# The small half of the turned head outputs: its subtraction moves from GpSimd to VectorE, behind the row-sum reciprocals

## The edit

The subtraction `oT - oT_hi` of tile s - 5 leaves the GpSimd program. It is put into the VectorE program behind the reciprocal of the row sums of tile s - 4, with the same operands and the same semaphore for its end. It waits also for the Wo product of the tile before, which reads the same `oT_lo`; VectorE had no such wait behind the reciprocal.

```diff
@@ GpSimd, step(s)
                 if s:
                     hidden_lo(turned[0])
-                if tile_in(n5):
-                    pool.wait_ge(oT_hi_ok, n5 + 1)
-                    nc.gpsimd.tensor_tensor(oT_lo[:, :, :], oT[:, :, :], oT_hi[:, :, :].bitcast(F32), ALU.subtract).then_inc(oT_lo_ok, 1)
                 p = norm_pair(s)
                 if p is not None:
                     pool.wait_ge(h0_mv_ok, 2 * p + 2)
@@ VectorE, step(s)
                     dve.wait_ge(sum_ok, n4 + 1)
                     after(dve, inv_x_ok, n4)
                     nc.vector.reciprocal(row_inv[:, :], row_sum[:, :]).then_inc(inv_ok, 1)
+                if tile_in(n5):
+                    dve.wait_ge(oT_hi_ok, n5 + 1)
+                    after(dve, at_sum, n5)
+                    nc.vector.tensor_tensor(oT_lo[:, :, :], oT[:, :, :], oT_hi[:, :, :].bitcast(F32), ALU.subtract).then_inc(oT_lo_ok, 1)
                 if p is not None:
                     dve.wait_ge(h0_rstd_ok, p + 1)
                     after(dve, xn_turned, p)
```

## The program it belongs to

```python
attn = jax.nn.softmax(scores, axis=-1)                      # 64 clips, 16 heads, 62 x 62
out = jnp.einsum('bhqk,bhkd->bhqd', attn, vh)
out = out.transpose(0, 2, 1, 3).reshape(B, S, D_MODEL)      # 256 columns
h = h + out @ Wo
h = h + ffn(layernorm(h))                                   # four experts, 256 -> 1024 -> 256
```

## Baseline

| what | before |
| --- | --- |
| time, median of three runs | 1132.96 us |
| profiled execution: own time / span | 1135.17 us / 1133.0 us |
| PE busy | 1065.4 us, 94% |
| DVE (VectorE) busy | 630.5 us, 56% |
| ACT (ScalarE) busy | 626.5 us, 55% |
| POOL (GpSimd) busy | 299.1 us, 26% |
| chain that ended last | PE 78%, DVE 8%, POOL 6%, ACT 4%, issue 3% |
| of it, `POOL oT_lo L525` | 1% |

### Its profile

One profiled execution on the slowest core, in us unless ns is written; L12 is line 12 of the kernel. 1 busy time (PEld: TensorE's weight loads), 2 busy tenths in 40 slices (PEclk: granted clock), 3 DMA queues, 4 the chain that ended last, 5 costly groups with the idle time before them and its releaser, 6 DMA issues.

```text
span 1133.0 us, 22258 instructions
## 1 busy us (share of the span) xinstructions
PE 1065.4 (94%) x8920; PEld 989.9 (87%) x8920; DVE 630.5 (56%) x1311; ACT 626.5 (55%) x1303; POOL 299.1 (26%) x353
## 2 busy tenths in 40 slices
PE   4978689999999999789999999999999999999997
PEld 4867689999999998689989999999999999999997
DVE  2545558777777778667665323324555465334333
ACT  3454567777767666666665554444444444444443
POOL 3565544555555543442221000100000000000000
PEclk9998889999999999899999999999999999999999
DMA  5202100111111002121101111122111211113211
GB/s 174 77 19 74 37 13 26 37 38 38 37 38 37 19 20 97 52 100 31 37 21 36 55 44 65 37 111 72 37 36 37 73 36 37 55 55 86 78 55 36
DMA packets 29370, 58.50 MB, mean 52 GB/s; under 512 B 3410, under 2 KB 19540, under 8 KB 28244
## 3 DMA queue, kind: packets, MB, share of 16 engines
q1 hardware_dynamic: 29268, 57.09, 15.6%
HBM read 44.89 MB, written 12.19 MB: 50 GB/s over the span
## 4 chain that ended last, share of the span: by engine, by line
PE 78%; DVE 8%; POOL 6%; ACT 4%; issue 3%; DMA 0%; SPq 0%; ACTq 0%; DVEq 0%; POOLq 0%
PE psum L992 24%; PE psum L993 23%; PE psum L994 23%; PE psum L1101 2%; DVE probs L916 2%; DVE row_max L910 1%; PE psum L1138 1%; POOL probs L516 1%; DVE fh_lo L795 1%; POOL oT_lo L525 1%; POOL we_lo L494 1%; PE psum L1111 1%; PE psum L1169 1%; POOL x_lo L470 1%; POOL we_lo L489 1%
## 5 line engine op out<-in xcount | busy, mean ns | idle before, releaser
L795 DVE TENSOR_TENSOR fh_lo<-psum,fh_hi 128x496 fp32r<-128x496 f32 x256 | 172.4, 674 | 337.0 <-ACT fh_hi L618 337.0
L992 PE MATMUL psum<-we_hi,fh_hi 128*128 128x256 f32 x1024 | 290.5, 284 | 6.0 <-DVE fh_lo L795 3.2
L993 PE MATMUL psum<-we_lo,fh_hi 128*128 128x256 f32 x1024 | 289.1, 282 | 0.0
L994 PE MATMUL psum<-we_hi,fh_lo 128*128 128x256 f32 x1024 | 288.9, 282 | 0.0
L614 ACT ACTIVATE psum<-psum,b1T 128x496 f32<-128x496 f32 x168 | 108.9, 648 | 244.5 <-PE psum L994 244.5
L992 PE MATMUL psum<-x_hi,we_hi 128*128 128x248 f32 (+1 forms) x688 | 231.5, 337 | 0.6 <-DVE fh_lo L795 0.6
L993 PE MATMUL psum<-x_lo,we_hi 128*128 128x248 f32 (+1 forms) x688 | 228.8, 333 | 0.0
L994 PE MATMUL psum<-x_hi,we_lo 128*128 128x248 f32 (+1 forms) x688 | 228.4, 332 | 0.0
L992 PEld LDWEIGHTS psum<-we_hi,fh_hi 128*128 128x128 f32 x1024 | 194.6, 190 | 15.3 <-DVE fh_lo L795 4.7
L993 PEld LDWEIGHTS psum<-we_lo,fh_hi 128*128 128x128 f32 x1024 | 194.5, 190 | 6.0
L994 PEld LDWEIGHTS psum<-we_hi,fh_lo 128*128 128x128 f32 x1024 | 195.0, 190 | 0.0
(11 more groups left out here) (141 smaller groups left out, 1828.3 us busy)
## 6 DMA issues: line engine op xcount, KB each, us to landing
x_hi<-x_spill SPq DMA_DIRECT2D x21, 496.0 KB, 3.5
x_lo<-x_spill SPq DMA_DIRECT2D x21, 496.0 KB, 4.4
x_raw<-in_xT_dram SPq DMA_DIRECT2D x16, 496.0 KB, 3.5
we_raw<-in_w_dram SPq DMA_DIRECT2D x6, 1024.0 KB, 7.7
x_spill<-x_hi SPq DMA_DIRECT2D x16, 248.0 KB, 2.5
x_spill<-x_lo SPq DMA_DIRECT2D x16, 248.0 KB, 2.7
out_dram<-resid SPq DMA_DIRECT2D x16, 192.0 KB
resid<-in_w_dram SPq DMA_DIRECT2D x2, 1024.0 KB, 6.9
```

Source lines behind the costliest of these rows:

```text
L795: nc.vector.tensor_tensor(fh_lo[:, i % SLOTS, :, 0:S], ps_f_clips(i), fh_hi[:, i % SLOTS, :, 0:S].bitcast(F32), ALU.subtract).then_inc(f_l ...
L992: nc.tensor.matmul(dst, lhs_hi, rhs_hi, start=first, stop=False)
L993: nc.tensor.matmul(dst, lhs_hi, rhs_lo, start=False, stop=False)
L994: return nc.tensor.matmul(dst, lhs_lo, rhs_hi, start=False, stop=last)
```

## On the chip

The kernel now needs 1.4% more time.

The kernel with the change takes 1150.09 us (median, 1148.96 to 1150.56), against 1133.18 us before in the same comparison: a ratio of 1.0141, 95% interval 1.0127 to 1.0155. It is slower by 16.9 us. A second comparison, on another chip, gave 1148.83 against 1134.26 us, ratio 1.0128 (1.0113 to 1.0143), 14.6 us.

What follows compares the result with a forecast made beforehand. TensorE, busy 94% of the span, was taken to bound the kernel, idling until oT_lo is there. Delays of 11.4 and 3.4 us less about 1.3 make 13.5 us: 1146.5 us predicted, range 1142.5 to 1149.5.

Steps and rivals of the forecast that it cites:

- The product starts 0.71 us later in an even step, and in the odd step a new wait of 0.43 us comes up: Wo product start: even step 223.64 to about 224.35 us; odd step 240.40, without a wait, to 240.83 us.
- Both delays are passed on in full: TensorE is continuous behind the Wo product, so the 0.71 us and 0.43 us delays reach the end undiminished.
- The 0.41 us on VectorE is about paid for, by GpSimd's earlier root for the pair norm: Odd steps: GpSimd's earlier root lets xn scaling start earlier, about paying for VectorE's 0.41 us; off the chain in steady steps.
- 16 waits at 0.71 us, 8 at 0.43, less 1.3 for the late steps and the last tile, 13.5 us: Total slowdown at the Wo product: 11.4 us from waits, 3.4 us from odd steps, about 1.3 us off, making 13.5 us.
- The strongest way to no slowdown, slack and a freed GpSimd: Slack behind the product absorbs delays, freed GpSimd saves 0.73 us in few steps: about 1131.5 us; 4% faster, 4% within 0.2%.

## Looking back

### Why the forecast of a slowdown was right, and 1 to 3 us short

**The main cause.** The kernel takes 16.9 us (1.41%) more in one comparison and 14.6 us (1.28%) in another mainly because the remainder of the head outputs, `oT_lo`, is ready later: TensorE's product with Wo cannot start before it is there. VectorE works through its program in order, and in the new place the subtraction stands behind the row sum and the reciprocal of the next tile, 1.19 and 0.25 us long, which begin while ScalarE is still making the operand. So it starts 1.12 us after its operand is ready, and that outweighs its being shorter (0.36 us on VectorE, 0.73 us on GpSimd). The Trainium skill, page "GPSIMD Engine Reference", section "Engine selection", puts two-input elementwise work on GpSimd at about twice VectorE's time; the trace agrees, with these two numbers. What moved the kernel is the end of the operation, and that came later. In steps 10 to 27 of the program the product started 0.67 to 0.71 us later in each even step, where TensorE had waited for it already (mostly 0.3 us), and 0.36 to 0.41 us later in each odd one, where up to step 23 it had not: 9.6 us together, the larger part of the loss. Two kernels show that it is the place. With the subtraction on VectorE but in front of the row sum, the kernel took 1128.28 us against 1135.29 us before, 0.57% faster; the even steps 10 to 24 won 0.44 to 0.47 us each at a full clock, and the rest of the gain came in part from a higher granted clock in steps 5 to 8 (0.91, before 0.83). With the subtraction left on GpSimd and only made to wait for the reciprocal, it took 1169.89 against 1134.26 us, 3.2% slower.

**"The product starts 0.71 us later in an even step, and in the odd step a new wait of 0.43 us comes up": right.** The starts slipped by 0.67 to 0.71 us and 0.36 to 0.41 us (the idle time that shows in an odd step is 0.22 to 0.25 us). The odd step is smaller since the subtraction took 0.36 us, not the 0.41 us borrowed from another one.

**"Both delays are passed on in full": right for steps 10 to 27.** The slips of these 18 steps add up to 9.6 us in the trace, and the kernel with the change in these steps alone was slower by 9.4 us (0.83%, 0.68 to 0.98%). Nothing behind the product took a delay up in these steps.

**"The 0.41 us on VectorE is about paid for, by GpSimd's earlier root for the pair norm": no cost in the steady steps, but not for that reason, and not free behind them.** The earlier root is there: in the odd step the `xn` scaling starts 0.45 us behind the start of the reciprocal, before the change 1.11 us. But it was not needed. A second, unread subtraction on VectorE, with GpSimd's left in place and so no earlier root, did not move the product by more than 0.1 us in any of steps 6 to 25, but cost 4.0 us in all (0.35%, 0.24 to 0.46%), from steps 26 to 30. In steps 26 and 27 the chain that ended last runs over VectorE, which gave 0.55 us, and TensorE was granted half of its clock in three stretches (459, 476 and 500 us), where the kernel before had one. That this is most of the 4.0 us is read from the traces: of ten executions of that kernel, the one with a mean granted clock of 0.978 took 1135.04 us, no more than the kernel before, and the seven at 0.975 took 1139.05 to 1140.45 us. The kernel with the change has three such stretches as well, from 472, 489 and 513 us.

**"16 waits at 0.71 us, 8 at 0.43, less 1.3 for the late steps and the last tile, 13.5 us": 3.4 us short of the first measurement, 1.1 us of the second (14.6 us).** The term that was mis-sized is the last one. The late steps 28 and 29 hold two of the 16 waits, 1.4 us, and with the 1.3 us taken off almost nothing was left for them; they gave 3.08 us in the trace. The other terms came out closer: steps 10 to 27, with ten of the waits and the eight odd steps, were 10.5 us in the sum and 9.6 us in the trace. Steps 5 to 9 came out near it only in total: four waits, 2.8 us in the sum, and 2.6 us in the trace, of which 0.95 us was there before the change acts, about 1.0 us came in step 5, 1.7 us in steps 6 and 7, and 1.1 us was given back in steps 8 and 9. Step 28 slipped by 2.23 us; with the subtraction moved in steps 5 to 9 and 28 to 36 only, it was 0.71 us. The other 1.5 us, by the traces, is TensorE at half clock behind the wait of the step before. The same work in the kernel before and, below, in the kernel after (busy us and instructions of each engine, then the granted clock, 1.00 being 2.4 GHz and 0.50 being 1.2 GHz):

```profile
core 0: us, PE busy (x) PEld busy (x) DVE busy (x) ACT busy (x) POOL busy (x), PEclk, DMA share, GB/s
459.00:463.00 4.00, 3.99 (x38) 3.81 (x41) 2.39 (x9) 3.23 (x8) 1.69 (x4) 1.00 0.00 0
```

```profile
471.00:475.00 4.00, 3.84 (x21) 3.84 (x22) 2.57 (x9) 2.81 (x6) 0.88 (x2) 0.62 0.00 0
```

It is 21 matmuls in 4 us at a mean of 0.62, where the kernel before got through 38 at 1.00; from 472 to 475 us the clock is at 0.50 throughout. The other direction exists too: in steps 8 and 9 the product caught up 1.12 us. The same steps in the kernel before and, below, after:

```profile
140.00:158.00 18.00, 14.91 (x134) 13.87 (x135) 10.59 (x19) 12.71 (x31) 8.46 (x10) 0.78 0.01 1
158.00:177.00 19.00, 19.00 (x176) 18.10 (x176) 11.25 (x27) 10.90 (x27) 8.36 (x9) 0.87 0.17 54
```

```profile
143.00:161.00 18.00, 13.66 (x134) 12.62 (x135) 11.05 (x21) 13.27 (x33) 7.02 (x7) 0.91 0.00 1
161.00:179.00 18.00, 18.00 (x175) 17.08 (x174) 11.22 (x28) 10.19 (x24) 8.32 (x8) 0.91 0.18 57
```

The granted clock rose from 0.78 and 0.87 to 0.91 in both. The Trainium skill, page "TensorE: Matmul & The Clock Gate", section "The HAM clock gate", says that a block sets this clock by how busy TensorE has been lately; that fits with where the low stretches lie, next to waits, but does not tell which wait brings one. The kernel with the change in the steady steps alone had the same 2.05 us wait in front of the product of step 27 as the full change, and kept a clock of 1.00 behind it; its product, and the stretch from it on:

```profile
469.42 0.39 PE L999 MATMUL psum<-wo_hi,oT_hi 128*128 128x256 f32 x1 [2.05 <-DVE oT_lo L941]
...
469.00:475.00 6.00, 5.58 (x52) 4.75 (x52) 3.12 (x11) 4.77 (x11) 0.88 (x2) 1.00 0.00 0
```

**What stays open.** The change in steps 10 to 27 (0.83%) and in the rest (0.28%) add up to 1.11%, the whole measures 1.28 and 1.41%. The half-clock stretch at 471 us, which is in both traces of the full change and in neither of the parts, accounts for 1.5 us of it. The remainder, 0.4 to 1.9 us, is within the intervals; no run isolates it. What decides whether the clock falls behind a wait is open too: no kernel here held everything else fixed and changed that alone. About 0.95 us of the 15.2 us between the first two profiled executions was there before the change acts, where both programs are the same; the trace of the second measurement has it too, and no run tells where it comes from.

**The strongest way to no slowdown, slack and a freed GpSimd, did not come true.** The delays of steps 10 to 27 were passed on in full, and no step shows a gain from GpSimd's freed 0.73 us: where the product caught up most, in steps 8 and 9, TensorE's wait for it was longer than before (3.76 us for 3.09, 0.24 for none). GpSimd is busy for 23.8 us less and stood idle for it: in the even step it waited 2.96 us for the next statistics.

### What to carry to other kernels

When an operation moves to a faster engine, compare the two ends, not the two durations: take the time at which its operand is ready, add what stands in front of it in the new engine's order, and only then its length. Here the faster engine lost 1.3 to 1.4% in one place and won 0.6% two instructions earlier (part of that by the clock), so the position in the order is a choice of its own. Where the consumer is on the chain and runs without a gap behind it, sum the slips over each kind of step that the trace shows, and keep a margin for a few microseconds of TensorE's clock at waits of several microseconds.

### What the runs showed of the hardware that was not expected

TensorE's granted clock fell to 1.2 GHz in short stretches that came with details far smaller than themselves: with one unread VectorE operation of 0.36 us more per step the traced execution had three such stretches between 450 and 515 us in place of one, and 3.9 of the 5.1 us that it slipped lie in the two steps with the new ones. In the 14 executions of the kernel before in one comparison, the two at a mean granted clock of 0.980 took 1133.18 and 1133.71 us, the three at 0.977 1135.77 to 1136.01 us.

VectorE's record of one and the same subtraction, 128x256 with both operands in SBUF, is 0.36 us where it directly follows the reciprocal (28 of its 32 instances in the kernel with the change; the first two took 0.70 us) and 0.43 us where it follows a wait (all 32 with the subtraction in front of the row sum). So the 0.42 us of a multiplication of the same size that reads PSUM does not show a price of PSUM; what stands before an operation must be alike when two durations are compared.
